# Two attention masks added by row halves, and five instruction queues in a new order

## The chip, the core and the metric

The kernel runs on one core of a Trainium2 chip. The metric is the device time of one execution in microseconds (us), the median of several executions. The core's engines are TensorE (PE in the profile, with its weight loads as PEld), VectorE (DVE), ScalarE (ACT), GpSimd (POOL), and SyncE (SP), which here only issues DMAs. Each has a queue of its own and runs it in order; they meet by semaphores.

## The reference, cut to what matters

Two transformer-like layers for 32 sequences of 256 tokens with 128 features: attention 0, eight gated experts, attention 1, and a gated FFN with block-quantised (FP4 grid) operands.

```python
# L0_attn, 16 heads of 8 features
scores = einsum('bhnd,bhmd->bhnm', q, k) / sqrt(dh)
scores = where(tril, scores, -inf)           # causal
out = softmax(scores) @ v ; out @ W_proj
# L0_ffn: 8 experts, silu(x Wg) * (x Wu), Wd, summed by routing weights
# L1_attn: ALiBi slopes, causal by -10000, s/(|s|+1), ((s+1)/2)**2, normalised
# L1_ffn: fp4(x) @ fp4(w_gate).T, fp4(x) @ fp4(w_up).T, silu * , fp4(h) @ fp4(w_down).T
```

## The kernel before

Each sequence passes through a pipeline of eight stages. One `body(i)` per engine holds the work of several sequences at different stages: `nn = i+2` (attention 0's Q and K), `nx = i+1` (its row maxima), `a0 = i` (attention 0), `f0 = i-1` (experts), `a1 = i-2` (attention 1), `t1 = i-3` (its end and the FFN's gate) and `f1 = i-4` (the FFN's end). `e3 = i+3` loads and normalises. `run_bodies` runs i from -3 to 35; the middle ones are a hardware loop of two bodies. The calls in the five `body` functions are written out by hand, and that text is the order of each queue: an engine that waits for a semaphore holds up everything that is written behind it.

Heads go in pairs: head 0 of a pair lies on rows 0 to 63 of the array, head 1 on rows 64 to 127, so that their score matmuls (`tile_position` (0,0) and (64,0)) run at the same time into two PSUM banks. Per sequence there are eight pairs in each of three ladders:

- `max_pair` (lines 477 to 496): attention 0's scores in one layout. PE writes the mask (L489) and the scores (L492, L495) into `MX`, and DVE's `read_max` (L1126) reduces them. A pair waits for the read of the one before. `max_parts`, `turn_max`, `copy_max` (ACT, L820) and SP's `stack_max` bring the maxima back as rows of Q.
- `scores0` (L516, 519, 522, all in bank `SC[1]`) and ACT's `exp_pair` (L825): attention 0's probabilities. Each pair waits for the exp of the one before.
- `scores1` (the same L519, 522, without a mask), ACT's `a1_abs` (L832) and `a1_rcp` (L838, L840), DVE's `g_pair` (L1157), ACT's `square` (L845) and POOL's `prob_pair` (L1478): attention 1's probabilities.

A mask is a matmul of an identity with a 128 x 128 triangle of -1e30, before the scores are accumulated on top of it. It uses all 128 rows, so it is one matmul of 256 columns a head, one head after the other.

The other calls of PE that come up below are `values` (L560, 128 x 32 tiles, so the array works in column tiles), `downs` (L621), `ups`, `gates`, `turn_x` (L453), `f1_turn` (L646; both share bank `MB`, so `f1_turn(1)` waits for ACT's `f1_copy_hT(0)`, L876 and 877), `f1_gate`, `route` and `turn_out` (L569, which waits for ACT's `copy_out`, L849). At the start DVE also quantises the FFN's weights (`quantise_gates`, `quantise_weights`, L982 to 999), and PE turns them (`turn_fp4_weights`).

Of the kernel before, what the change touches and what calls it, by code (L numbers as in the profile page):

```python
# [15 lines left out]
P = 128  # L16
# [54 lines left out]
def build(nc, B, x, wq0, wk0, wv0, bq0, bk0, bv0, wo0, bo0, wg, wu, wd, wr, temp,  # L71
          wq1, wk1, wv1, wo1, slopes, power, fg, fu, fd, out):
    ctx = ExitStack()
    with ctx:
# [32 lines left out]
        causalT = sb("causalT", [P, P], BF16)  # L107
        tri = sb("tri", [P, E, E])
# [88 lines left out]
        w_loaded = sem("w_loaded")  # L197
        const_ready = sem("const_ready")
# [106 lines left out]
        def _(sp):  # L305
# [13 lines left out]
            for dst, src in loads:  # L319
                sp.dma_start(dst[:], src).then_inc(w_loaded, 16)  # L320
            load_x(1)
# [68 lines left out]
            def body(i, par):  # L390
# [3 lines left out]
                if isinstance(i, int) and i == -1:  # L394
                    place_rows()
# [12 lines left out]
                if active(f1):  # L408
                    store(f1)

# [4 lines left out]
        def _(pe):  # L415
# [60 lines left out]
            def max_pair(n, par, p):  # L476
# [10 lines left out]
                for j in range(2):  # L487
                    diag = MX[:, j, 0:2 * T].rearrange("p (b k) -> p b k", k=T)[:, :, 0:P]
                    mm(diag, identb[:], causal[:, None, :].to_broadcast([P, 2, P]), start=True, stop=False,  # L489
                       skip_group_check=True)  # L490
# [16 lines left out]
            def scores(a, n, par, p, slot):  # L507
# [6 lines left out]
                if masked:  # L514
                    for j in range(2):
                        mm(o[:, j, P:BLK], identb[:], causalT[:, None, :].to_broadcast([P, 2, P]), start=True, stop=False,  # L516
                           skip_group_check=True)
# [71 lines left out]

            def route(n):  # L590
# [66 lines left out]
            def body(i, par):  # L657
                nn, nx, a0, f0, a1, t1, f1 = i + 2, i + 1, i, i - 1, i - 2, i - 3, i - 4
                odd = 1 - par
                if active(f1):  # L660
                    f1_up(f1)
                if active(a1):
                    turn_x(2, a1, MB)
                if active(f0):
                    gates(f0, 1)
# [4 lines left out]
                if active(a0):  # L670
                    scores0(a0, par, 0)
# [4 lines left out]
                if active(f0):  # L676
                    ups(f0, 1)
                if active(a1):
                    make_v("a1", a1, par)
                if active(nn):  # L680
                    make_qk("a0", nn, par)
                if active(a0):
                    scores0(a0, par, 1)
                if active(t1):
                    turn_out("a1", t1)
                if active(f0):
                    ups(f0, 2)
                if active(a0):
                    scores0(a0, par, 2)
                if active(f0):  # L690
# [5 lines left out]
                if active(a0):  # L696
                    values("a0", a0, 0)
                    scores0(a0, par, 4)
                if active(t1):
                    project("a1", t1)  # L700
                if active(a0):
                    values("a0", a0, 1)
                    scores0(a0, par, 5)
                if active(f0):
                    downs(f0, 0)
# [892 lines left out]
```

## Time and profile before

| | |
|---|---|
| median of 3 runs | 1938.81 us (1937.17 to 1941.86) |
| the profiled execution's own time | 1936.37 us |
| its span, first to last instruction | 1934.6 us |
| mean granted clock of TensorE | 0.850 of full speed |
| PE busy | 1567.3 us, 81% of the span |
| DVE busy | 1402.5 us, 72% |
| ACT busy | 1389.5 us, 72% |
| POOL busy | 796.8 us, 41% |

The busy shares are means over the whole span. One round of the loop's work (one sequence) has parts in which different engines have no gap, so the views below are of one round, from about 995 to 1050 us, and of the first 75 us. In them "x2" means that two instructions of a line are merged into one row.

### The profile page before, as it was taken

The numbers are of one execution on the slowest core, as the hardware profiler recorded it, in microseconds if no ns is written. First come the engines' busy times: TensorE is split into PE (matmuls) and PEld (weight loads), VectorE is DVE, ScalarE is ACT, GpSimd is POOL, SyncE is SP. The second block draws the span as 40 slices with busy tenths as digits, with TensorE's granted clock in tenths as the row PEclk, the third lists the DMA queues.
The fourth block names the chain that finished last, engine by engine and source line by source line (L and its number), as shares of the span: only waits on it lengthen the run. The fifth ranks groups of instructions, "written<-read, shape, count | busy, mean of one in ns | idle before, by whom it ended". The sixth has DMA issues, their size and how long they took to land. (4 is left out here: it accounts for less than half of the span.)

```text
span 1934.6 us, 40321 instructions
## 1 busy us (share of the span) xinstructions
PE 1567.3 (81%) x12813; PEld 974.1 (50%) x12813; DVE 1402.5 (72%) x3592; ACT 1389.5 (72%) x2061; POOL 796.8 (41%) x1029
## 2 busy tenths in 40 slices
PE   1577798888888898888888988888888988887644
PEld 1244455555555555555555555555555555554422
DVE  7355677777877778777777777778777777776544
ACT  3236777887877777877777778878777778777662
POOL 4033344435444444445444454444444454344311
PEclk9978887888898988888898988888988888787766
DMA  3112222221222222221222222221222222101100
GB/s 90 48 61 74 74 67 62 67 64 55 74 76 74 74 63 68 62 67 52 76 77 74 69 67 64 65 68 52 76 77 74 66 63 70 59 26 50 50 28 9
DMA packets 106086, 122.29 MB, mean 63 GB/s; under 512 B 19940, under 2 KB 89220, under 8 KB 101928
## 3 DMA queue, kind: packets, MB, share of 16 engines
q1 hardware_dynamic: 106024, 121.52, 20.6%
q8 instruction: 32, 0.52, 0.1%
q14 instruction: 30, 0.25, 0.0%
HBM read 90.79 MB, written 29.62 MB: 62 GB/s over the span
## 5 line engine op out<-in xcount | busy, mean ns | idle before, releaser
L825 ACT ACTIVATE work<-sc 128x768 f32<-128x768 f32 x256 | 207.7, 812 | 225.5 <-PE sc L522 225.4
L1126 DVE TENSOR_REDUCE mx<-max_scores 128x6 f32<-128x768 f32 x256 | 243.9, 953 | 138.2 <-PE max_scores L495 137.8
L1500 POOL TENSOR_TENSOR work<-work,wts_all 128x512 f32<-128x512 f32 x128 | 225.0, 1770 | 271.1 <-DVE work L1249 255.6
L1157 DVE SCALAR_TENSOR_TENSOR work<-sc,work 128x768 f32<-128x768 f32 x256 | 241.2, 953 | 64.4 <-ACT work L840 39.1
L1478 POOL TENSOR_SCALAR_AFFINE_SELECT work<-work 128x512 f32<-128x512 f32 x256 | 163.4, 644 | 235.5 <-ACT work L845 232.5
L832 ACT ACTIVATE work<-sc,mhalf 128x768 f32<-128x768 f32 x256 | 225.4, 892 | 42.5 <-PE sc L522 42.3
L560 PE MATMUL ot<-work,V_a 128*32 128x256 f32 (+1 forms) x4096 | 247.3, 365 | 0.1
L519 PE MATMUL sc<-QS_a,KS_a 64*128 64x256 bf16 x1024 | 155.4, 300 | 104.0 <-DVE work L1157 91.4
L1448 POOL TENSOR_SCALAR veps<-mv 128x2 f32<-128x2 f32 x128 | 29.4, 229 | 492.7 <-DVE mv L1088 489.9
L840 ACT ACTIVATE work<-work 128x768 f32<-128x768 f32 x256 | 215.8, 843 | 8.1
L838 ACT ACTIVATE work<-work 128x768 f32<-128x768 f32 x256 | 216.4, 845 | 1.1
L845 ACT ACTIVATE work<-work 128x768 f32<-128x768 f32 x256 | 209.9, 832 | 1.4 <-issue 1.1
L560 PEld LDWEIGHTS ot<-work,V_a 128*32 128x32 f32 x4096 | 114.8, 117 | 108.6 <-issue 55.3
L519 PEld LDWEIGHTS sc<-QS_a,KS_a 64*128 64x128 bf16 x1024 | 51.3, 97 | 200.9 <-DVE work L1157 122.6
L621 PE MATMUL sc<-Wd,work 128*128 128x128 f32 x1024 | 148.5, 289 | 0.7 <-DVE work L1249 0.7
L489 PE MATMUL max_scores<-causal,identb 128*128 128x256 bf16 x512 | 119.9, 324 | 33.6 <-DVE mx L1126 27.6
L611 PE MATMUL sc<-xT,Wu 128*128 128x256 f32 x512 | 141.3, 399 | 1.3 <-ACT work L871 1.0
L621 PEld LDWEIGHTS sc<-Wd,work 128*128 128x128 f32 x1024 | 124.4, 192 | 21.8 <-issue 20.9
L601 PE MATMUL sc<-xT,Wg 128*128 128x256 f32 x512 | 127.4, 394 | 2.0 <-DVE work L1157 2.0
L1455 POOL TENSOR_SCALAR xh<-x_a,mv,rstd 128x128 f32<-128x128 f32 x128 | 114.6, 901 | 15.8 <-POOL rstd L1450 15.8
L522 PE MATMUL sc<-QS_a,KS_a 64*128 64x128 bf16 x1024 | 120.8, 232 | 0.0
L807 ACT COPY xT<-mm_b 128x256 f32<-128x256 f32 x96 | 35.1, 366 | 109.4 <-PE mm_b L453 109.4
(189 smaller groups left out, 3341.1 us busy)
## 6 DMA issues: line engine op xcount, KB each, us to landing
wts_all<-wts_dram SPq DMA_DIRECT2D x32, 1024.0 KB, 5.0
parts_a<-qkp_a SPq DMA_DIRECT2D x128, 192.0 KB, 2.1
QS_a<-parts_a SPq DMA_DIRECT2D x128, 96.0 KB
KS_a<-parts_a SPq DMA_DIRECT2D x128, 96.0 KB
QS_a<-parts_a SPq DMA_DIRECT2D x128, 64.0 KB
KS_a<-parts_a SPq DMA_DIRECT2D x128, 64.0 KB
x_in<-in_x SPq DMA_DIRECT2D x32, 128.0 KB, 2.1
QS_a<-parts_a SPq DMA_DIRECT2D x128, 32.0 KB
```

Source lines behind the costliest of these rows:

```text
L519: mm(o[:, j, 0:T], k[j][:, 0:P], q[j][:], start=not masked, stop=not masked, skip_group_check=True, tile_position=(HALF * j, 0))
L560: last = mm(o[:, 0:cols], V[a][:, t, h, :], src, start=g % 2 == 0 and t == 0, stop=g % 2 == 1 and t == 1, tile_position=(0, c), skip_group ...
L621: last = mm(SC[0][:, t, 0:D], hg[:, e, t * P:(t + 1) * P], Wd[:, e, :], start=e == 0, stop=e == E - 1)
L825: A(PT["a0"][p % RING0][:], SC[1][:, :, 0:BLK], ACT.Exp, scale=DH ** -0.5).then_inc(at["a0", "p_exp"], 1)
L832: A(r, SC[(p + 1) % 2][:, :, 0:BLK], ACT.Abs, bias=mhalf[:, 0:1]).then_inc(s_abs, 1)
L838: A(r, r, ACT.Ln, bias=1.0).then_inc(s_log, 1)
L840: A(r, r, ACT.Exp, scale=-1.0).then_inc(s_rcp, 1)
L845: A(z, z, ACT.Square).then_inc(s_gg, 1)
L1126: V_.tensor_reduce(mx3[:, 2 * p:2 * p + 2, :], MX[:, :, 0:BLK].rearrange("p j (b k) -> p j b k", k=P), AX.X, ALU.max).then_inc(s_max_read, 1)
L1157: V_.scalar_tensor_tensor(PT["a1"][p % RING1][:], SC[(p + 1) % 2][:, :, 0:BLK], 0.5, rcp[p % RRING][:], ALU.max, ALU.mult).then_inc(s_g, 1)
L1478: return G.affine_select(out=z, in_=z, compare_op=ALU.is_ge, fill=fill, base=0, pattern=[[0, 2], [0, 2], [1, P]], channel_multiplier=-1)
L1500: G.tensor_tensor(z, z, wts_all[:, :, 2 * u:2 * u + 2].rearrange("p t e -> p e t"), ALU.mult).then_inc(s_weighed, 1)
```

## The change

1. Masks. The triangle and the identity are also kept with their row halves exchanged (`identb_x`, `causal_x`, `causalT_x`, six DMAs on SP in the setup). Each head adds its mask with the 64 rows of its own half, in two passes: one half of the identity over 2 x 128 columns, the other over 2 x 64 columns, since the rest of that half is not masked. That is four mask matmuls a pair in place of two, and the two heads' matmuls of a pass are in different halves of the array.
2. The five `body` functions list their calls in another order. In the setup, DVE's `split_slopes` and `quantise_gates` stand ahead of the first `norm`, and `quantise_weights` ahead of the second.
3. A function `warm` is added, and nothing calls it.

```diff
+                rows = [slice(HALF * j, HALF * (j + 1)) for j in range(2)]
+                for low, k0 in ((True, 0), (False, HALF)):
+                    for j in range(2):
+                        eye, tri_ = (identb, causal) if low == (j == 0) else (identb_x, causal_x)
+                        diag = MX[:, j, 0:2 * T].rearrange("p (b k) -> p b k", k=T)[:, :, k0:P]
+                        mm(diag, eye[rows[j], :], tri_[rows[j], None, k0:P].to_broadcast([HALF, 2, P - k0]), start=low,
+                           stop=False, skip_group_check=True, tile_position=(HALF * j, 0))
...
+                    for low, q1 in ((False, P), (True, HALF)):
+                        for j in range(2):
+                            eye, tri_ = (identb, causalT) if low == (j == 0) else (identb_x, causalT_x)
...
                 if active(a0):
                     values("a0", a0, 2)
-                if active(f0):
-                    downs(f0, 3)
-                if active(a0):
                     values("a0", a0, 3)
+                if active(a1):
+                    scores1(a1, par, 1)
```

PE in the loop, from the last rounds of `downs` to the second pair of attention 1 (`sc0`, `sc1` are the banks of `SC`; `QS_a1`, `KS_a1` belong to attention 1, `work` with `Wd` is `downs`, `ot` is `values`). Before:

```order
L621 MATMUL sc0<-Wd,work 128x128 x4
L539 ISA
L540 REGISTER_ALU
L519 MATMUL sc1<-QS_a1_1,KS_a1_1 128x256 x2
L522 MATMUL sc1<-QS_a1_1,KS_a1_1 128x128 x2
L483 ISA
L489 MATMUL max_scores<-causal,identb 128x2x128 x2
L492 MATMUL max_scores<-KS_a0_0,QS_a0_0 128x128 x2
L495 MATMUL max_scores<-KS_a0_0,QS_a0_0 128x256 x2
L560 MATMUL ot<-work,V_a0 32x256 x4
L560 MATMUL ot<-work,V_a0 32x128 x4
L621 MATMUL sc0<-Wd,work 128x128 x4
```

The same place of the change, with the last masked pair of attention 0 ahead of it:

```order
L537 MATMUL sc1<-causalT_x,identb_x 128x256
L537 MATMUL sc1<-causalT,identb 128x256
L537 MATMUL sc1<-causalT,identb 128x2x64
L537 MATMUL sc1<-causalT_x,identb_x 128x2x64
L540 MATMUL sc1<-QS_a0_1,KS_a0_1 128x256 x2
L543 MATMUL sc1<-QS_a0_1,KS_a0_1 128x128 x2
L647 MATMUL sc0<-Wd,work 128x128 x4
L560 ISA
L561 REGISTER_ALU
L540 MATMUL sc1<-QS_a1_1,KS_a1_1 128x256 x2
L543 MATMUL sc1<-QS_a1_1,KS_a1_1 128x128 x2
L581 MATMUL ot<-work,V_a0 32x256 x4
```

The last `downs` and one `max_pair` now stand ahead of attention 1's first pair, and `values` directly behind it.

ACT in the loop, around `f1_copy_hT(0)` (`hqT`; `sc0,mhalf` and `sc1,mhalf` are `a1_abs`, the last ones are pairs 6 and 7). Before:

```order
L845 ACTIVATE work<-work 128x768
L830 REGISTER_ALU
L832 ACTIVATE work<-sc1,mhalf 128x768
L830 REGISTER_ALU
L832 ACTIVATE work<-sc0,mhalf 128x768
L875 ISA
L876 COPY hqT<-mm_b 128x256
L877 COPY hqT<-mm_b 96x128
L838 ACTIVATE work<-work 128x768
```

In the change:

```order
L867 ACTIVATE work<-work 128x768
L852 REGISTER_ALU
L854 ACTIVATE work<-sc1,mhalf 128x768
L897 ISA
L898 COPY hqT<-mm_b 128x256
L899 COPY hqT<-mm_b 96x128
L867 ACTIVATE work<-work 128x768
L852 REGISTER_ALU
L854 ACTIVATE work<-sc0,mhalf 128x768
```

The copy now stands between the `a1_abs` of pair 6 and that of pair 7.

DVE in the setup, behind the bias (`x_in` with `stats` is the first sequence's `norm`, `fgu` is `quantise_gates`). Before:

```order
L1026 TENSOR_TENSOR bo<-mm_b,bo 128x128
L1084 BN_STATS stats<-x_in 128x6 x2
L1087 BN_AGGR mv<-stats 128x2
L1088 BN_AGGR mv<-stats 128x2
L1029 CAST slope_b<-slope 1x16
```

In the change, its end of the setup work that came ahead:

```order
L1017 TENSOR_TENSOR qv<-qv,qm 88x512
L1019 TENSOR_TENSOR qv<-qv,qm 88x512
L1020 TENSOR_TENSOR fgu<-qv,qsc 88x512
L1105 BN_STATS stats<-x_in 128x6 x2
L1108 BN_AGGR mv<-stats 128x2
L1109 BN_AGGR mv<-stats 128x2
```

The first `norm`, on which the first sequence's whole chain hangs, has moved behind the 18 rows of `split_slopes` and `quantise_gates`.

## Rows read from the trace of the kernel before

**Rows 1.** L820 (one a sequence) in two windows: count, first and last start.

```profile
L820 ACT COPY mT<-max_scores x23: 348/348/349, 419.6 to 1621.0; 48x256 bf16<-48x256 bf16 x23
L820 ACT COPY mT<-max_scores x30: 348/348/365, 151.3 to 1733.6; 48x256 bf16<-48x256 bf16 x30
```

**Rows 2.** Windows of one round: length, busy by engine, granted clock, DMA share, GB/s.

```profile
999.80:1018.20 18.40, 11.95 (x95) 6.22 (x95) 15.70 (x37) 18.22 (x26) 8.72 (x14) 0.80 0.14 45
1018.80:1050.00 31.20, 31.20 (x245) 21.15 (x245) 23.33 (x64) 20.60 (x32) 15.56 (x17) 0.91 0.25 77
...
1011.00:1017.80 6.80, 5.24 (x59) 2.46 (x55) 5.70 (x9) 6.74 (x11) 3.13 (x5) 1.00 0.06 19
1017.80:1024.60 6.80, 5.81 (x29) 3.44 (x30) 6.24 (x30) 6.71 (x14) 3.17 (x5) 0.50 0.01 4
```

**Rows 3.** ACT's timeline, both ends of its gapless part: start, length, idle before.

```profile
995.88 0.90 ACT L832 ACTIVATE work<-sc,mhalf 128x768 f32<-128x768 f32 x1 [0.63 <-PE sc L522]
...
997.68 0.84 ACT L840 ACTIVATE work<-work 128x768 f32<-128x768 f32 x1
999.08 0.59 ACT L849 COPY ots_a<-ot 128x512 f32<-128x512 f32 x1 [0.55 <-PE ot L560]
999.82 0.90 ACT L832 ACTIVATE work<-sc,mhalf 128x768 f32<-128x768 f32 x1 [0.15 <-PE sc L522]
...
1016.64 1.68 ACT L832 ACTIVATE work<-sc,mhalf 128x768 f32<-128x768 f32 x2
1018.21 0.38 ACT L876 COPY hqT<-mm_b 128x256 f32<-128x256 f32 x1
```

**Rows 4.** PE's timeline: the wait ahead of its gapless part.

```profile
1018.79 0.90 PE L646 MATMUL mm_b<-ident,hq 128*128 128x128 f32 x3 [1.67 <-ACT hqT L877]
```

**Rows 5.** PE's timeline around masks, scores, `downs` and `values`.

```profile
989.91 0.39 PE L516 MATMUL sc<-causalT,identb 128*128 128x256 bf16 x2
990.23 0.28 PE L519 MATMUL sc<-QS_a,KS_a 64*128 64x256 bf16 x2
990.35 0.22 PE L522 MATMUL sc<-QS_a,KS_a 64*128 64x128 bf16 x2
990.50 1.16 PE L621 MATMUL sc<-Wd,work 128*128 128x128 f32 x8
991.50 0.38 PE L489 MATMUL max_scores<-causal,identb 128*128 128x256 bf16 x2
991.81 0.23 PE L492 MATMUL max_scores<-KS_a,QS_a 48*128 48x128 bf16 x2
991.88 0.27 PE L495 MATMUL max_scores<-KS_a,QS_a 48*128 48x256 bf16 x2
...
995.41 0.28 PE L519 MATMUL sc<-QS_a,KS_a 64*128 64x256 bf16 x2
```

**Rows 6.** Setup: DVE's timeline.

```profile
10.70 0.13 DVE L1029 CAST slope_b<-slope 1x16 bf16<-1x16 f32 x1
...
19.70 0.48 DVE L1096 SCALAR_TENSOR_TENSOR qkr_a<-max_scores,bq,qkp_a 128x256 f32<-128x256 f32 x1
...
22.48 0.65 DVE L982 TENSOR_REDUCE qmax<-fgu 88x32 f32<-88x512 f32 x1
...
28.59 5.68 DVE L984 TENSOR_SCALAR qsc<-qmax 128x22 f32<-128x22 f32 x1
...
38.41 0.06 DVE L1060 MEMSET y<- 128x1 f32 x1
```

**Rows 7.** Setup and first sequences: PE's timeline.

```profile
42.42 0.69 PE L453 MATMUL max_scores<-ident,xh 128*128 128x128 f32 x2 [1.76 <-DVE y L1067]
...
47.49 0.61 PE L489 MATMUL max_scores<-causal,identb 128*128 128x256 bf16 x2 [1.84 <-DVE qkr_a L1097]
48.03 0.29 PE L492 MATMUL max_scores<-KS_a,QS_a 48*128 48x128 bf16 x2
...
73.04 0.64 PE L516 MATMUL sc<-causalT,identb 128*128 128x256 bf16 x2
```

More of the change, by code:

```diff
@@ L486, in max_pair @@
                 k = [KS["a0"][par][half[j], p] for j in range(2)]
[L487 to L490, printed above, removed]
+                if p == 0 and isinstance(n, int) and n == 0:
+                    pe.wait_ge(exchanged, 16 * 6)
+                rows = [slice(HALF * j, HALF * (j + 1)) for j in range(2)]
[5 more added lines that the diff above has]
+                           stop=False, skip_group_check=True, tile_position=(HALF * j, 0))
                 for j in range(2):
@@ L588, in project, with warm @@
                 last.then_inc(at[a, "projected"], 1)
+            def warm(k):
+                for _ in range(k):
+                    mm(MX[:, 1, BLK:BLK + P], identb[:], causalT[:], start=True, stop=True, skip_group_check=True)
             def route(n):
@@ L663, in body @@
                     turn_x(2, a1, MB)
-                if active(f0):
-                    gates(f0, 1)
+                if active(t1):
+                    values("a1", t1, 2)
+                if active(a0):
+                    scores0(a0, par, 0)
                 if active(a1):
@@ L701, in body @@
                 if active(a0):
+                    scores0(a0, par, 4)
                     values("a0", a0, 1)
+                if active(nx):
+                    max_pair(nx, odd, 0)
+                if active(a0):
                     scores0(a0, par, 5)
@@ L705, in body @@
                     downs(f0, 0)
+                    downs(f0, 1)
                 if active(nx):
-                    max_pair(nx, odd, 0)
+                    max_pair(nx, odd, 1)
                 if active(a0):
@@ L747, in body @@
                 if active(nx):
-                    max_pair(nx, odd, 4)
+                    max_pair(nx, odd, 5)
                 if active(a1):
                     scores1(a1, par, 5)
+                if active(nx):
+                    max_pair(nx, odd, 6)
+                if active(a1):
+                    values("a1", a1, 0)
                 if active(a0):
@@ L902, in body @@
                 if active(a0):
+                    exp_pair(a0, 3)
                     exp_pair(a0, 4)
@@ L920, in body @@
                     a1_rcp(a1, 2)
+                    square(a1, 0)
+                    a1_abs(a1, 3)
+                    a1_rcp(a1, 3)
                     square(a1, 1)
[L922 removed]
+                    a1_abs(a1, 4)
                     square(a1, 2)
[L924 to L925 removed]
+                    a1_rcp(a1, 4)
+                    a1_abs(a1, 5)
                 if active(t1):
@@ L928, in body @@
                 if active(a1):
-                    a1_rcp(a1, 4)
-                    a1_abs(a1, 5)
-                    square(a1, 3)
+                    a1_rcp(a1, 5)
                 if active(a0):
@@ L1288, in body @@
                 odd = 1 - par
+                if isinstance(i, int) and i == -3:
+                    split_slopes()
+                if isinstance(i, int) and i == -3:
+                    quantise_gates()
                 if active(f1):
@@ L1400, in body @@
                     f1_residual(f1)
-                if isinstance(i, int) and i == -3:
-                    split_slopes()
-                if isinstance(i, int) and i == -3:
-                    quantise_gates()
-                if isinstance(i, int) and i == -2:
-                    quantise_weights()
-                if isinstance(i, int) and i == -2:
-                    scale_weights()
             run_bodies(dve, body)
```

209 lines of the change are left out of this document (101 added, 108 removed).

## The prediction

> **What bounds the kernel now.** The busy shares of the page (81% PE) do not tell what sets the pace, so I looked for one round first. The copy of the maxima runs once a sequence: 23 of them lie between 419.6 and 1621.0 us, which is 22 rounds of 54.61 us, and from 151.3 to 1733.6 us there are 29 intervals [rows 1]. So 29 rounds of nearly one length make up over four fifths of the time, and a saving per round counts 29 times.
>
> Then the windows of one round show two parts [rows 2]. From 999.8 to 1018.2 ACT is busy 18.22 of 18.40 us, while PE has only 11.95 us of work: ACT sets the pace. From 1018.8 to 1050.0 PE is busy 31.20 of 31.20 us and ACT 20.60. The timelines show where the one hands over to the other. PE ends its last long wait (1.67 us) at 1018.79, when ACT has copied `hqT` for `f1_turn(1)` [rows 4]. PE then has no gap until attention 1's first score pair, which starts at 995.41 in the round shown, so at 1050.02 in the next [rows 5]. ACT answers with `a1_abs(0)` and its Ln and Exp, waits 0.55 us for `copy_out`, since that needs the `values` behind this pair on PE, and has `a1_abs(1)` at 999.82 [rows 3]. From there it works without a gap to the copy of `hqT` at 1018.21 [rows 3]. The round is this circle: PE's head 31.2 us (1018.8 to 1050.0), the handover 4.4 us (995.41 to 999.82), ACT 18.4 us (999.82 to 1018.21), and 0.6 us from its copy to PE: 54.6 us. DVE and POOL are on it only where they pass work on.
>
> **The change, part by part.**
>
> ACT's part. The order rows show `a1_abs` of pair 7 behind the copy of `hqT` instead of ahead of it. The two last `a1_abs` take 1016.64 to 1018.21, so one takes 0.79 us [rows 3]: **-0.79**. All else ahead of the copy is the same work in another order. Its feeders: `scores1(7)` now stands ahead of `f1_turn(0)` and waits for `g_pair(5)`, but about 2 us of PE and DVE work follow that Ln and Exp, against about 3.5 us that ACT has to do before it wants the copy. I count no new gap.
>
> PE's head. The order of a pair with a mask reads: two masks from 989.91, scores at 990.23, second scores at 990.35, next work at 990.50 [rows 5]. Two matmuls one in each row half over 256 columns take 0.12 us together (990.23 to 990.35), over 128 columns 0.07 us (991.81 to 991.88) [rows 5]. Two full-height masks of 256 columns take 0.32 us up to the scores; two times 0.12 of it is columns, and 0.08 us is left for the passage from the full array to row halves. A new mask costs 0.12 + 0.07 = 0.19 us, which is 0.05 less in columns, and needs no passage between mask and scores. It can need one ahead of it. Walking through PE's list, with each call as full array, column tiles (`values`) or row halves, I count 54 passages in a whole round before and 40 now, and in the head 29 and 24. The head holds nine masked pairs now: 9 x -0.05 = -0.45, and 5 x -0.08 = -0.40. But the head also takes in more: the fourth `downs` (one takes 1.00 us, 990.50 to 991.50 [rows 5]) and `max_pair(1)` at its new size (0.12 + 0.07 + 0.07 + 0.12 = 0.38 us). Sum: **+0.53**. Where PE waits (the rest of the round) cheaper masks buy nothing.
>
> That price of two extra matmuls is read from rows where the two halves run together. The Trainium skill, TensorEngine Tiling, section Instruction Overhead, says that each matmul has about 60 cycles of overhead; as an estimate from that page, two more a pair would cost 50 ns at full clock if nothing hid them, which would eat the 0.05 us of columns and make the head +0.98. The rows show no such cost for a 128-column pair, so the sum does not use it.
>
> The handover. Behind `scores1(0)` there are now only the two `values` and then `scores1(1)`; `downs(3)` and two `max_pair` are gone from there. So `copy_out` waits for ACT itself: `a1_abs(0)` 0.47 us after the pair, its Ln and Exp done 2.64 us later (997.68 + 0.84 - 995.88), and from `copy_out` to `a1_abs(1)` 0.74 us, which is 3.85 us against 4.41 [rows 3, 5]: **-0.56**.
>
> The circle by rows: -0.79 + 0.53 - 0.56 = **-0.82 us a round**. Costed at nothing in it: `turn_out` of attention 1 now ahead of `scores0(1)`, with `copy_out` ahead of `exp_pair(0)`. It is covered by `ups(1)`; without that cover it would cost the 0.59 us of the copy [rows 3]. The later `split` of attention 1 on DVE delays SP's row copies by under 1 us; they have about 2 us of slack before `scores1(0)`, and beyond that each us is one on the round.
>
> The clock. From 1017.8 to 1024.6 the granted clock is 0.50 while PE holds 5.81 us of work [rows 2], of which the head's dense start is most: at full clock that work takes half, so this stretch costs the circle up to 2.9 us. It comes after PE's wait of 1.67 us. In the new order I get 1.2 us for that wait, and the head arrives earlier in such a stretch or after it. The bounds are 0 and -2.9 us; nearest to the row is that most of the stretch stays, so I take **-0.5**.
>
> The round becomes 54.6 - 1.3 = 53.3 us, and 29 of them give -38 us.
>
> The setup. The first `norm` now waits for `split_slopes` and `quantise_gates`, which run from 10.70 to 19.70: +9.0 us on the first sequence's chain. `quantise_weights` (22.48 to 38.41, with one 5.68 us instruction beside POOL's clears [rows 6]) then starts later, and the second `norm`, which was ahead of it, behind. If that one instruction shrinks, the second `turn_x` moves from 42.42 to about 50, else to 55 [rows 6, 7]. The ladder of eight `max_pair` runs at half clock there, with 0.54 us for two masks (47.49 to 48.03 [rows 7]); about 0.25 us less each gives 2 us back. `scores0` of the first sequence, at 73.04 [rows 7], also waited for the third `turn_x` until now, which stands behind it in the new list. I get +3 us there, between 0 and +9, and -3 us from the cheaper masks in the two sequences after it, where nothing fills PE. Net 0, from -3 to +9.
>
> Sum: the profiled execution's own time of 1936.4 (span 1934.6) - 38 = 1898.7. The median of the runs shown is 2.4 us above that execution, so the forecast for the median is **1901 us**.
>
> **The rivals.**
>
> Deeper gain. The head no longer meets the half-clock stretch. For it: the circle is shorter and PE's wait ahead of the head smaller. Against: a wait stays there. Price: 54.6 - 0.82 - 2.9 = 50.9 us a round, 29 x -3.7 = -108, so 1831 us; half of that relief gives 1873.
>
> Nothing is left. In the new list `route` stands behind the eighth `max_pair`, so ACT's exp for the routing comes later; from 1011.0 to 1017.8 the clock is full now [rows 2]. If it is half there, I get 1.0 us of wait on ACT, and the rows' -0.82 is gone: 1939 us, with the setup 1936 to 1948. For it: PE is busy only 5.24 of 6.8 us there, and the change takes mask work out of it. Against: the stretch is full now.
>
> Slower, by one mechanism: the clock falls in the ACT part and stays down longer. If the half clock reaches from there and covers 3.4 us more of the head than now, that is 1.7 us more on PE: -0.8 + 1.0 + 1.7 = +1.9 a round, 29 times +55, so 1994 us. It decides once more than 0.8 us a round comes back, which is 1.6 us more of the head at half clock. The Trainium skill speaks for this one: TensorE: Matmul & The Clock Gate, section HAM oscillation, says that a PE which idles between bursts is set back to half clock and starts the next burst cold. The trace agrees in that its half-clock window begins in PE's wait [rows 2, 4]; it does not show how far the clock would fall with less work between the waits.
>
> That the change does nothing of what it says is ruled out for the masks by the order rows; a mask that is no cheaper would leave the head at +1.4 and the round near 54.6.
>
> **How the numbers follow.** Forecast (own range 1880 to 1925) 0.47; deeper gain 0.25; nothing left 0.12; slower 0.16. Within 0.3% (about 6 us) is what a measurement of this kernel can't tell from no change. So faster 0.72, same 0.12, slower 0.16. The range for 8 in 10 goes from 1840, into the deeper gain, to 1950, which takes in the setup's worst and the start of the slower case.
>
> **What would show it.** Right: rounds of 52.5 to 54 us; a masked pair of `scores0` with 0.19 us from mask to scores; `copy_out` with no wait behind `a1_rcp(0)`; ACT gapless from `a1_abs(1)` to the first `hqT` copy in about 17.6 us; PE gapless in the head; first `scores0` near 76 us. Wrong: a new wait in the head (`turn_out`, `scores1(0)` on its rows), `route_exp` waiting over 0.5 us, rounds that stay at 54.6, or another share of half clock.

## The result and the profile after

| | before | after |
|---|---|---|
| median | 1939.03 us (1937.17 to 1941.86, 4 runs) | 1927.24 us (1924.03 to 1928.93, 4 runs) |
| profiled execution, own time | 1936.37 us | 1928.93 us |
| its span | 1934.6 us | 1927.2 us |
| mean granted clock of TensorE | 0.850 | 0.785 |
| PE busy | 1567.3 us | 1566.5 us |

The ratio is 0.9936, with a 95% interval from 0.9918 to 0.9954: 12 us faster where 38 were forecast. PE is as busy as before although its masks have fewer columns, and its clock is lower. Both say where to look.

First the round, by ACT's copy of the maxima (count, durations in ns, first and last start), here L842:

```profile
L842 ACT COPY mT<-max_scores x22: 382/384/386, 413.2 to 1560.0; 48x256 bf16<-48x256 bf16 x22
L842 ACT COPY mT<-max_scores x30: 359/383/386, 148.9 to 1723.8; 48x256 bf16<-48x256 bf16 x30
```

(1560.0 - 413.2) / 21 = 54.61 us: to the hundredth the round of before [rows 1]. All 29 intervals from 148.9 to 1723.8 have a mean of 54.31 us (54.56 before, by the same rows), so what there is of a gain lies at the two ends. The single starts show the way into the round, here of the change, then of the kernel before:

```profile
71.76 0.36 ACT L842 COPY mT<-max_scores 48x256 bf16<-48x256 bf16 x1 [18.04 <-PE max_scores L520]
...
251.05 0.36 ACT L842 COPY mT<-max_scores 48x256 bf16<-48x256 bf16 x1
304.30 0.38 ACT L842 COPY mT<-max_scores 48x256 bf16<-48x256 bf16 x1
358.71 0.38 ACT L842 COPY mT<-max_scores 48x256 bf16<-48x256 bf16 x1
413.21 0.38 ACT L842 COPY mT<-max_scores 48x256 bf16<-48x256 bf16 x1
467.77 0.38 ACT L842 COPY mT<-max_scores 48x256 bf16<-48x256 bf16 x1
522.36 0.38 ACT L842 COPY mT<-max_scores 48x256 bf16<-48x256 bf16 x1
```

```profile
310.85 0.35 ACT L820 COPY mT<-max_scores 48x256 bf16<-48x256 bf16 x1
365.09 0.35 ACT L820 COPY mT<-max_scores 48x256 bf16<-48x256 bf16 x1
419.58 0.35 ACT L820 COPY mT<-max_scores 48x256 bf16<-48x256 bf16 x1
```

The intervals of the change are 53.25, 54.41, 54.50, 54.56, 54.59. The first is no full round: the FFN's end gets its first sequence only at its close, as its first `f1_turn(1)` is at 302.53 us:

```profile
302.53 0.90 PE L672 MATMUL mm_b<-ident,hq 128*128 128x128 f32 x3 [0.71 <-ACT hqT L899]
```

From 54.41 on, what the intervals lack to 54.61 halves each time (0.20, 0.11, 0.05, 0.02). The kernel before comes to it in the same way behind its first such turn: 54.24 and 54.49 by the rows, then 54.56 and 54.62. A schedule whose sum is simply smaller would start at its length and stay there. Both kernels are drawn to one length, and the changed one has no full round near the forecast 53.3.

The windows of one round say by what. The first and third are the head (`f1_turn(1)` to `scores1(0)`) and the rest of the round, the second is the half-clock part of the head, the fourth the whole half-clock stretch around it, the last a full-clock stretch. Columns are as in the windows of before; the number behind POOL's "(x...)" is the granted clock.

```profile
1012.10:1043.60 31.50, 31.50 (x280) 22.96 (x281) 23.84 (x63) 21.46 (x33) 16.18 (x17) 0.90 0.23 76
1012.10:1018.30 6.20, 6.20 (x31) 3.82 (x32) 5.00 (x22) 6.12 (x12) 1.73 (x4) 0.50 0.01 4
1043.60:1066.70 23.10, 16.87 (x154) 9.63 (x154) 18.78 (x49) 21.23 (x32) 8.88 (x14) 0.62 0.19 57
...
994.40:1018.30 23.90, 19.77 (x128) 11.49 (x129) 19.22 (x54) 22.53 (x37) 10.59 (x18) 0.50 0.13 39
1018.40:1048.90 30.50, 28.53 (x306) 21.00 (x304) 23.27 (x58) 19.96 (x29) 14.35 (x14) 1.00 0.28 91
```

From 994.4 to 1018.3 the clock is 0.50 (1.2 GHz) without a break, then 1.00 for the 30.5 us shown. Before, two stretches of 6.8 us a round were at half clock, of which one began in the wait ahead of the head and the stretch before it was full [rows 2]. The other one of before:

```profile
1004.20:1011.00 6.80, 5.43 (x30) 3.10 (x30) 5.57 (x13) 6.74 (x10) 4.78 (x9) 0.51 0.09 29
```

Now nearly all of ACT's part runs with PE at half clock, and the head begins as before with about 6 us of it.

ACT's part, from its own timeline:

```profile
989.46 0.90 ACT L854 ACTIVATE work<-sc,mhalf 128x768 f32<-128x768 f32 x1 [0.63 <-PE sc L543]
...
992.01 0.57 ACT L871 COPY ots_a<-ot 128x512 f32<-128x512 f32 x1
992.48 0.90 ACT L854 ACTIVATE work<-sc,mhalf 128x768 f32<-128x768 f32 x1
...
1008.13 0.37 ACT L829 COPY xT<-mm_b 128x256 f32<-128x256 f32 x1 [0.53 <-PE mm_b L462]
...
1009.84 0.27 ACT L884 ACTIVATE eneg<-mm_b,ntinv 128x16 f32<-128x16 f32 x1 [0.59 <-PE mm_b L619]
...
1011.52 0.37 ACT L898 COPY hqT<-mm_b 128x256 f32<-128x256 f32 x1
```

`copy_out` has no wait any more, as forecast. From `a1_abs(1)` to the copy of `hqT` it takes 1011.52 - 992.48 = 19.04 us, not 17.6 and not the 18.4 of before [rows 3]: it waits 0.53 us for `turn_x(1)` and 0.59 us for `route`, both PE work at half clock. PE around the head:

```profile
1012.10 0.90 PE L672 MATMUL mm_b<-ident,hq 128*128 128x128 f32 x3 [0.71 <-ACT hqT L899]
...
1042.07 0.28 PE L537 MATMUL sc<-causalT_x,identb_x 64*128 64x256 bf16 x1
...
1042.25 0.27 PE L540 MATMUL sc<-QS_a,KS_a 64*128 64x256 bf16 x2
...
1042.51 1.16 PE L647 MATMUL sc<-Wd,work 128*128 128x128 f32 x8
1043.60 0.28 PE L540 MATMUL sc<-QS_a,KS_a 64*128 64x256 bf16 x2
```

The wait ahead of the head is 0.71 us (1.67 before [rows 4]). The masks of a pair take 0.18 us to the scores (0.32 before [rows 5]) and the pair 0.44 us to the next work (0.59). The step on the masks is as forecast.

In the setup, PE's second `turn_x` and its first sequence:

```profile
49.65 0.66 PE L462 MATMUL max_scores<-ident,xh 128*128 128x128 f32 x2 [6.01 <-issue]
...
54.69 0.39 PE L505 MATMUL max_scores<-causal,identb 64*128 64x256 bf16 x1 [1.84 <-DVE qkr_a L1118]
```

It is 7.2 us later than before (42.42 [rows 7]), where about 50 us was forecast. The first `scores0` is at 77.4 us (near 76 forecast).

### The profile page after: what moved, and what is told of

Read it like the earlier page. It is cut to its first block and busy times, and to the rows that moved or that the text cites. A ratio compares the mean times of both kernels' runs of the same rounds, so it can differ in the third digit from the quotient of the medians.

```text
span 1927.2 us, 42365 instructions
## 1 busy us (share of the span) xinstructions
PE 1566.5 (81%) x13837; PEld 1048.5 (54%) x13837; DVE 1397.5 (73%) x3592; ACT 1392.5 (72%) x2061; POOL 808.9 (42%) x1029
## 5 line engine op out<-in xcount | busy, mean ns | idle before, releaser
L1521 POOL TENSOR_TENSOR work<-work,wts_all 128x512 f32<-128x512 f32 x128 | 220.0, 1738 | 203.5 <-DVE work L1270 202.0
L581 PE MATMUL ot<-work,V_a 128*32 128x256 f32 (+1 forms) x4096 | 256.1, 381 | 35.2 <-POOL work L1499 34.7
L581 PEld LDWEIGHTS ot<-work,V_a 128*32 128x32 f32 x4096 | 123.2, 122 | 145.6 <-issue 111.6
L1485 POOL TENSOR_TENSOR xb<-x_in,bo 128x256 f32<-128x256 f32 x32 | 25.8, 807 | 296.8 <-DVE x_a L1205 296.8
L505 PE MATMUL max_scores<-causal,identb 64*128 64x256 bf16 (+1 forms) x512 | 112.6, 311 | 35.1 <-DVE mx L1147 33.1
L1469 POOL TENSOR_SCALAR veps<-mv 128x2 f32<-128x2 f32 x128 | 46.0, 360 | 223.8 <-DVE mv L1109 216.0
L647 PE MATMUL sc<-Wd,work 128*128 128x128 f32 x1024 | 139.2, 284 | 0.7 <-DVE work L1270 0.7
L1476 POOL TENSOR_SCALAR xh<-x_a,mv,rstd 128x128 f32<-128x128 f32 x128 | 126.6, 995 | 15.8 <-POOL rstd L1471 15.8
L543 PE MATMUL sc<-QS_a,KS_a 64*128 64x128 bf16 x1024 | 128.7, 247 | 0.0
L505 PE MATMUL max_scores<-causal_x,identb_x 64*128 64x256 bf16 (+1 forms) x512 | 110.8, 311 | 0.0
```

Of the source, the lines that this page charges most:

```text
L505: mm(diag, eye[rows[j], :], tri_[rows[j], None, k0:P].to_broadcast([HALF, 2, P - k0]), start=low, stop=False, skip_group_check=True, tile_ ...
L581: last = mm(o[:, 0:cols], V[a][:, t, h, :], src, start=g % 2 == 0 and t == 0, stop=g % 2 == 1 and t == 1, tile_position=(0, c), skip_group ...
L647: last = mm(SC[0][:, t, 0:D], hg[:, e, t * P:(t + 1) * P], Wd[:, e, :], start=e == 0, stop=e == E - 1)
L1521: G.tensor_tensor(z, z, wts_all[:, :, 2 * u:2 * u + 2].rearrange("p t e -> p e t"), ALU.mult).then_inc(s_weighed, 1)
```

## The experiments

Two measures serve below. **The round** is from the copies of the maxima. **The head** (H) and **the rest** (R) of a round are the two windows used above. Lost to the clock is a window's length times (1 - its clock), so H at full clock for the kernel after is 31.50 - 0.10 x 31.50 = 28.35, and before 31.22 - 0.09 x 31.22 = 28.4. Half clock a round is twice what is lost. Each ratio is to the kernel before on the same chip, whose median lies between 1935.95 and 1939.47 us, so runs are compared by their ratios: 0.001 is 1.9 us.

**The masks alone (e1).** Old order, new masks.

```diff
-                    mm(diag, identb[:], causal[:, None, :].to_broadcast([P, 2, P]), start=True, stop=False,
+                        mm(diag, eye[rows[j], :], tri_[rows[j], None, k0:P].to_broadcast([HALF, 2, P - k0]), start=low,
```

> The old order with the new masks (identity and triangle in row halves, six more DMAs in the setup). Theory A, the clock holds the round: the rounds stay at 54.6 us whatever PE's head saves, and only the first sequences, which are slower there, shorten: 1930 to 1937 us, with more half clock per round than before. Theory B, the circle's rows add up and the new order has new waits that ate them: the head saves 9 x 0.05 + 4 x 0.08 = 0.8 us a round, so rounds of 53.8 and about 1912 us.

**The order alone (e2).** The changed kernel with the old masks, so the same lines the other way round.

> The new order with the old masks. Theory A (the clock holds the round): rounds of 54.6 again and 1930 to 1942 us, since the setup costs 7 us and the early rounds give it back. Theory B (the new order has waits that ate the gain): rounds about 0.9 us longer than those of the changed kernel, 55.5, and about 1953 us.

Measured: masks alone 1928.65 us (ratio 0.9957, 0.9939 to 0.9976), order alone 1937.37 us (1.0008, 0.9998 to 1.0018). So the masks alone give 8 of the 12 us, and the order alone nothing. A round of each, head and rest, masks first:

```profile
1007.99:1038.13 30.14, 30.14 (x263) 21.23 (x263) 23.16 (x61) 20.62 (x32) 15.06 (x16) 0.91 0.26 79
1038.13:1062.65 24.52, 17.57 (x170) 10.13 (x169) 19.67 (x50) 22.01 (x33) 9.63 (x16) 0.70 0.17 53
```

```profile
964.14:995.52 31.38, 31.38 (x260) 21.62 (x261) 24.55 (x66) 21.36 (x33) 15.03 (x17) 0.95 0.24 76
995.52:1018.76 23.24, 17.79 (x142) 8.86 (x141) 18.12 (x46) 21.23 (x32) 8.89 (x14) 0.63 0.18 56
```

The masks take 1.1 us out of the head (31.22 before) and the rest grows by 1.1, from 23.38 to 24.52. The order alone costs the head 1.4 us at full clock (29.8 against 28.4). Half clock a round rises from 13.6 us to 20.5 in both. And both hold the round at 54.61 us, as theory A said (masks alone are a little under its range of times); the order-alone kernel comes to it from above, with intervals of 55.42, 55.02, 54.83, 54.72 and 54.66 us.

**Filler matmuls (e3 to e6).** The theory was then that the clock takes the gain. Fillers, 128 columns of bf16 that nobody reads, keep PE busy in its longest waits. In the changed kernel there are 38 a round:

```diff
+            def warm(bank, k):
+                for _ in range(k):
+                    mm(bank[:, 0:P], identb[:], causalT[:], start=True, stop=True, skip_group_check=True)
...
+                    warm(MB, 8)
                     turn_out("a0", a0)
+                    warm(MB, 6)
                     turn_normalised("a0", a0)
+                    warm(OT, 8)
                     project("a0", a0)
+                    warm(OT, 3)
                     turn_x(3, t1, MB)
+                    warm(OT, 5)
                     scores1(a1, par, 5)
+                    warm(OT, 8)
                     values("a1", a1, 0)
```

> The changed kernel, with 38 extra matmuls a round (128 bf16 columns each, result never read) where PE waits in the part that ACT paces: 8 ahead of attention 0's turn_out, 6 ahead of turn_normalised, 8 ahead of project, 3 ahead of turn_x(3), 5 ahead of scores1(5), 8 ahead of values(0) of attention 1. The work that counts is unchanged and PE has more to do. Theory A (the clock holds the round): half clock shrinks from 24 us of each 54.6, and the round falls to 51 to 53 us: 1830 to 1885 us. Theory B (waits, not the clock): no gain, and a loss of up to 0.5 us a round where a filler is in the way: 1927 to 1942 us.

The same in the kernel before, in its own waits (`turn_normalised`, `scores1(3)`, `make_v`, `max_pair(5)`; 35 fillers):

> The kernel before, with 35 extra matmuls of the same kind a round where its PE waits: 10 ahead of turn_normalised of attention 0, 14 ahead of scores1(3), 8 ahead of make_v, 3 ahead of max_pair(5). Theory A (the clock holds the round): its half clock of 13.7 us a round shrinks, and the round falls by up to the 2.9 us that the half clock costs the head: 1855 to 1910 us. Theory B: no gain, 1939 to 1955 us.

And those 35 in the masks-alone kernel, the 38 in the order-alone kernel:

> The old order, new masks, and the 35 extra matmuls that the kernel before had with old masks (1929.85 us, rounds of 54.51 on average). Clock theory: with the hold on the round loosened, the masks' saving in the head (0.8 us a round by my rows) shows: rounds of 53.7 and about 1906 us. If the new order is what the fillers need, the masks alone give nothing: 1922 to 1930 us.

> The new order, old masks, with the 38 extra matmuls that gave 1885.26 us with the new masks. Clock theory with a saving from both parts: the masks are worth 16 x 0.05 + 6 x 0.08 in the head's share of it, about 0.9 us a round, so rounds of 53.7 and about 1912 us. If the order did it all: 1885 to 1890 us.

| kernel | median us | ratio, interval | round us | half clock a round | mean clock |
|---|---|---|---|---|---|
| before | 1939.03 | | 54.61 | 13.6 | 0.850 |
| after | 1927.24 | 0.9936, 0.9918 to 0.9954 | 54.61 | 23.9 | 0.785 |
| before, filled | 1929.85 | 0.9967, 0.9952 to 0.9982 | 53.7 to 55.3 | 9.7 | 0.884 |
| masks alone, filled | 1930.47 | 0.9954, 0.9938 to 0.9971 | 54.6 | 17.1 | 0.832 |
| order alone, filled | 1929.89 | 0.9958, 0.9941 to 0.9974 | 54.61 | 7.9 | 0.901 |
| after, filled | 1885.26 | 0.9733, 0.9715 to 0.9752 | 52.06 / 53.75 | 10.2 | 0.883 |

The filled kernel before repeats six unequal rounds, and they too have a mean of 54.61 us, (1619.0 - 636.0) / 18:

```profile
L829 ACT COPY mT<-max_scores x19: 347/348/349, 636.0 to 1619.0; 48x256 bf16<-48x256 bf16 x19
```

Only the kernel with both parts leaves the old round, and it gains 39 us over the changed kernel (0.9936 to 0.9733). Its time is at the upper end of what the clock theory gave, that of masks alone, filled, at the upper end of no gain; the other two lie outside both of their ranges. One round of the one that gained, head and rest, and below it one of the order-alone kernel with the same fillers:

```profile
990.14:1020.37 30.23, 30.17 (x280) 21.99 (x281) 24.17 (x67) 21.36 (x33) 16.20 (x17) 0.94 0.24 79
1020.37:1042.21 21.84, 15.71 (x193) 9.71 (x192) 17.97 (x43) 21.09 (x32) 8.89 (x14) 0.91 0.20 60
```

```profile
960.45:993.21 32.76, 32.76 (x259) 22.58 (x259) 24.84 (x70) 21.46 (x33) 15.00 (x17) 0.91 0.23 73
993.21:1015.04 21.83, 16.75 (x180) 9.32 (x179) 17.14 (x40) 21.08 (x32) 8.87 (x14) 0.91 0.20 60
```

The rest falls to 21.84 us in both (to 22.13 in the other of the filled kernel's two rounds, whose head is 31.62): that is what the new order is worth when PE's clock is high there, 1.5 us less than before. ACT then has no gap from `a1_abs(1)` to the copy of `hqT`, 1041.63 - 1023.85 = 17.78 us:

```profile
1023.85 0.90 ACT L860 ACTIVATE work<-sc,mhalf 128x768 f32<-128x768 f32 x1
...
1041.63 0.37 ACT L904 COPY hqT<-mm_b 128x256 f32<-128x256 f32 x1
```

In the changed kernel as it is, 1.26 of these 1.5 us come back (23.10). In the order-alone kernel all of the 1.4 us that fillers take from the rest come back in the head (32.76 against 31.38), whose loss to the clock goes from 1.6 to 2.9 us.

**More fillers (e8).** 106 a round, in eight places.

> The changed kernel with 106 extra matmuls a round instead of 38, at eight places of the part that ACT paces. Clock theory: the remaining 10 us of half clock a round shrink, and the round falls from 52.8 to about 52: 1860 to 1880 us. If the fillers already do all they can, they only stand in the way: 1886 to 1900 us.

1904.21 us (0.9815, 0.9798 to 0.9832) with the clock at 0.925 and rounds of 52.2 to 56.5 us. A higher clock than with 38, and slower, beyond both ranges. The rest is at its 21.83 us in nearly every round, so no filler delays ACT's part; what grows is the head, to between 30.4 and 34.7 us. In the longest PE stands idle for 1.95 us ahead of `gates`, for nothing that the profile shows:

```profile
1169.72 2.79 PE L627 MATMUL sc<-xT,Wg 128*128 128x256 f32 x8 [1.95 <-issue]
```

Why it does so there stays open.

**No masks at all (e7).** Attention 0's masks left out (so its output is not causal), all else as in the changed kernel.

```diff
-                        mm(diag, eye[rows[j], :], tri_[rows[j], None, k0:P].to_broadcast([HALF, 2, P - k0]), start=low,
-                           stop=False, skip_group_check=True, tile_position=(HALF * j, 0))
```

> The changed kernel without any causal mask in attention 0 (so its attention 0 is not causal, and the output differs from the reference). That takes another 0.19 us from each of 16 pairs, 1.7 us of it in the head. Clock theory: the round stays at 54.6 us, or falls off to the next step below; at 54.6 the time is 1915 to 1927 us. Plain sum of rows: rounds of 52.9 and about 1878 us.

1906.04 us (0.9827, 0.9811 to 0.9844): the rounds stay at 54.6 for a while and then wander from 52.5 to 54.6. The nine masked pairs of the head alone hold 9 x 0.18 = 1.6 us of masks, 47 us over 29 rounds, of which 21 are seen. The time lies between the 1915 us of a held round and the 1878 of the plain sum.

**ACT's waits (e9).** `turn_x(1)` and `route` earlier.

```diff
                     max_pair(nx, odd, 6)
+                    turn_x(1, a0, MB)
                     values("a1", a1, 0)
-                    turn_x(1, a0, MB)
+                    route(a0)
                     max_pair(nx, odd, 7)
-                    route(a0)
```

> The changed kernel with turn_x(1) ahead of values(a1,0) and route ahead of the eighth max_pair again, as in the kernel before; this takes away the two waits of ACT (0.53 us before copy_xT(1), 0.59 us before route_exp) that made its part 19.0 us and not 17.6. Theory 'ACT's waits are the loss': the round falls by up to 1.1 us to 53.5, 29 times that is -32 us, so about 1895 us. Rival 'the round is held by the granted clock': the round stays at 54.61 us, the 1.1 us come back as a wait elsewhere or as more half clock, and the time is 1925 to 1931.

1932.89 us (0.9976, 0.9964 to 0.9987). Only half of the edit's aim was met, since `turn_x(1)` now waits on PE for ACT's other copy into `xT`, and `route` with it. Waits over four rounds (total, times, longest), PE's and then ACT's:

```profile
PE mm_b L462 <- ACT xT L829: 5.3, 4, 1.3
```

```profile
ACT eneg L884 <- PE mm_b L619: 2.5, 4, 0.6
```

ACT's wait for `turn_x(1)` is gone, that for `route` is still 0.6 us, and a new one of 0.4 us stands ahead of the copy of `hqT`. So this run does not test the 1.1 us by themselves; what it does show is a round that stays at 54.6 us.

**ACT's term undone (e11).** `a1_abs(7)` ahead of the copy of `hqT` again.

```diff
+                    a1_abs(a1, 7)
                     f1_copy_hT(f1, 0)
                     square(a1, 5)
-                    a1_abs(a1, 7)
```

> The changed kernel with a1_abs(7) ahead of f1_copy_hT(0) on ACT again; this undoes the -0.79 us a round of my sum and nothing else. Theory of my prediction (each us on the circle counts one for one): the round grows by 0.79 to 55.4 us, so +23 us, 1950. Rival 'the round is held by the granted clock': PE waits 0.8 us more ahead of f1_turn(1), the round stays at 54.61 us, the time within 4 us of 1927.

1931.14 us (0.9966, 0.9956 to 0.9976): 4 us more by the times and 6 by the ratios, and not 23. The copies of the maxima of these two, earlier route first:

```profile
L842 ACT COPY mT<-max_scores x22: 377/378/378, 417.0 to 1563.3; 48x256 bf16<-48x256 bf16 x22
```

```profile
L842 ACT COPY mT<-max_scores x22: 367/367/368, 416.5 to 1562.8; 48x256 bf16<-48x256 bf16 x22
```

Both are 54.59 us a round over these 21, and 54.61 where they are steady. In the second, rounds of 54.28 and 54.95 us alternate, with rests of 23.4 and 23.9 us (23.1 in the changed kernel) and heads of 30.9 and 31.05 (31.5): what the undone term adds on ACT, the head gives up in half clock.

**The setup (e10).** DVE's `split_slopes`, `quantise_gates`, `quantise_weights` and `scale_weights` at the end of their bodies again.

```diff
-                if isinstance(i, int) and i == -3:
-                    quantise_gates()
                 if active(f1):
                     f1_product(f1)
...
                     f1_residual(f1)
+                if isinstance(i, int) and i == -3:
+                    quantise_gates()
```

> The changed kernel with the setup work of VectorE (split_slopes, quantise_gates, quantise_weights, scale_weights) at the end of the bodies again, as before. The second turn_x came 7.2 us later in the changed kernel (49.6 against 42.4). Theory 'the setup's delay is in the time one for one': second turn_x back at 42 to 43 us, first copy of the maxima at 66 and not 72, the loop unchanged at 54.6 us a round, so 1920 to 1922 us. Rival 'the first rounds took it back already': these two early rounds of 38 us grow to 42, and the time is 1925 to 1930.

1924.06 us (0.9931, 0.9908 to 0.9953), 3 us less than the changed kernel by the times and 1 by the ratios, which their intervals don't separate. The second `turn_x` is at 44.83 us and the first copy at 67.0.

**Earlier route and setup in the filled kernel (e12), and there the setup alone (e13):**

> The changed kernel with the 38 filler matmuls a round of the faster variant (1885 us), route and turn_x(1) early, and VectorE's setup work at the end of the bodies. If ACT's two waits are on the path once the clock no longer holds the round, the round falls from 52.84 to about 52.2 (-20 us) and the setup gives up to 6 us: 1860 to 1870 us. Rival: with fillers those waits are only passed on to another feeder, and only the setup shows: 1879 to 1886 us.

> The filled variant of the changed kernel (1885 us, rounds of 52.06 and 53.75 us) with VectorE's setup work at the end of the bodies. e12 had this and the earlier route and lost all of the gain. If the earlier route was to blame there (PE waits up to 1.9 us for the copy of xT before turn_x(1)), the rounds stay at 52.8 us and the setup gives 3 us as it did without fillers: 1879 to 1884 us. Rival: where in the first rounds the clock's stretches fall decides, and rounds of 54.61 us come back with a small shift of the start: 1925 to 1938 us.

With both, 1938.16 us (0.9999, 0.9987 to 1.0010): the whole gain of the fillers is gone, and that of the change too, and the round is (1567.4 - 420.3) / 21 = 54.62 us. Of e12, the copies of the maxima, the two windows, and the longest of PE's waits:

```profile
L848 ACT COPY mT<-max_scores x22: 377/377/378, 420.3 to 1567.4; 48x256 bf16<-48x256 bf16 x22
```

```profile
965.25:995.64 30.39, 30.39 (x281) 22.16 (x281) 23.75 (x66) 21.37 (x33) 16.20 (x17) 0.94 0.26 79
995.64:1019.62 23.98, 16.98 (x192) 10.71 (x192) 18.10 (x46) 21.36 (x32) 8.89 (x14) 0.80 0.18 55
```

```profile
PE mm_b L462 <- ACT xT L835: 7.3, 4, 1.9
```

With the setup alone 1882.36 us (0.9710, 0.9694 to 0.9726), 3 us below the filled kernel, which again their intervals don't separate. So the calls moved forward did it, and not the start. The filled kernel has no such wait ahead of `turn_x(1)`, which makes it the likely cause; no run moves `turn_x(1)` or `route` alone.

**The filled kernel's own bounds (e14, e15).** `square(4)` moved behind the copy of `hqT`; and ten more fillers directly ahead of `f1_turn(1)`. The second's fillers reset part of the bank in which `values` of attention 1 is summing, so that part of its sum is lost; instructions and waits stay.

```diff
-                    square(a1, 4)
                     a1_abs(a1, 6)
                     f1_copy_hT(f1, 0)
+                    square(a1, 4)
```

```diff
+            def warm_ot(k):
+                for _ in range(k):
+                    mm(OT[:, T:T + P], identb[:], causalT[:], start=True, stop=True, skip_group_check=True)
...
+                    warm_ot(10)
                     f1_turn(f1, 1)
```

> The filled variant with square(4) of attention 1 moved on ACT from ahead of a1_abs(6) to behind f1_copy_hT(0), into the part of the round in which ACT has time. ACT has no gap there (18.1 us from a1_abs(1) to the copy). If ACT's part is on the path the round falls by up to 0.8 us to 52.0: -20 us, 1862 to 1870. Rival: PE's head starts 0.8 us earlier in the half-clock stretch and half or all of it comes back: 1875 to 1886.

> The filled variant with ten more filler matmuls directly ahead of f1_turn(1), in PE's wait of 1.0 to 1.3 us there. On average 4.9 us of PE's head ran at half clock in it, which costs 2.4 us a round. If that wait brings the half clock on, the head's part at half clock goes below 2 us and the round to about 51.4 us: 1840 to 1850 us. Rival: the stretch comes from the waits further ahead, and the time stays at 1880 to 1888, or the fillers get in the way by their own 0.5 us: up to 1900.

The first: 1888.69 us (0.9743, 0.9727 to 0.9760), no gain, as its rival said. In a round of 53.8 us the rest is down to 21.2 us and the head up to 32.5. The second: 1866.04 us (0.9625, 0.9609 to 0.9642), between the two expectations; the head's time at half clock falls from 4.9 to 1.1 us on average and the head from 31.0 to 30.0, while the half clock of the rest rises from 5.5 to 6.7 us and the rest from 22.0 to 22.4. The round is 52.3 us on average.

**The best versions (e16, e17).** The same ten fillers with `start=False`, so that all sums are kept, and the setup back; then 18 more fillers in the 0.5 us waits of the ladder.

> The fillers of e15 written so that they leave the sums of values(a1) alone, and VectorE's setup work at the end of the bodies. If e15's time was that of its clock and not of a changed sum, the round is again 52.2 us and the setup gives 3 us: 1860 to 1866 us. Rival: the gain was an accident of e15: 1880 to 1884 us as with the setup alone.

> e16 with 18 more filler matmuls in PE's waits of about 0.5 us ahead of scores1(4), max_pair(4), (5) and (6). If the half clock that is left (8 us a round, most of it in ACT's part) comes from these waits, the mean clock rises from 0.90 to above 0.93, ACT's waits in its part shrink and the round falls to about 51.5: 1838 to 1850 us. Rival: the fillers (0.05 us each at full clock) push the ladder of score pairs by what they last, and the time goes up to 1865 to 1885 us, as with the 106 fillers of e8.

1863.28 us (0.9612, 0.9596 to 0.9628), as expected, and 1861.32 us (0.9598, 0.9582 to 0.9614), not the 1838 to 1850 hoped for and not separated from the first: both beat the kernel before by 4%, with rounds of 52.3 us on average. A round of each, head and rest:

```profile
979.16:1009.15 29.99, 29.00 (x279) 21.50 (x280) 24.10 (x67) 21.39 (x33) 16.21 (x17) 1.00 0.25 80
1009.15:1031.93 22.78, 17.74 (x202) 11.72 (x202) 18.72 (x48) 21.41 (x32) 8.89 (x14) 0.82 0.19 58
```

```profile
982.42:1012.62 30.20, 30.20 (x279) 22.03 (x280) 24.19 (x67) 21.35 (x33) 16.17 (x17) 0.94 0.24 80
1012.62:1034.46 21.84, 15.99 (x221) 10.76 (x220) 18.36 (x45) 21.09 (x32) 8.87 (x14) 1.00 0.21 62
```

With the clock at 1.00 in the head, PE has gaps of 1 us there (29.00 busy of 29.99). With it at 1.00 in the rest, the rest is 21.84 us again: that is ACT's work (21.09 busy), and a higher clock does not shorten it. The second kernel has rounds with no half clock at all. The heads of two of them, and the rest of the first:

```profile
721.04:751.08 30.04, 29.01 (x281) 21.50 (x282) 24.06 (x67) 21.36 (x33) 16.15 (x17) 1.00 0.27 81
751.08:772.90 21.82, 16.02 (x221) 10.75 (x220) 18.42 (x45) 21.09 (x32) 8.87 (x14) 1.00 0.21 62
772.90:803.57 30.67, 29.07 (x280) 21.49 (x281) 24.79 (x68) 21.35 (x33) 16.17 (x17) 1.00 0.26 79
```

These rounds take 51.86 and 52.50 us, like the mean. So it is no longer the half clock that sets their length: PE is busy 29.0 us of such a head and waits 1.0 to 1.6, of it 0.6 us for ACT's copy of the maxima and 0.3 to 0.4 for DVE. It fits that the higher clock of the last kernel (0.94 for 0.90) brings nothing clear of noise.

## Why the prediction was wrong, step by step

The sign was right, and 1927 lies in the range of 1840 to 1950, but the forecast missed two thirds of the way: -12 us, not -38. What came is the rival in which nothing is left of the rounds' gain, though its time, 1936 to 1948, is missed as well, since the ends of the run gained. The step that failed is ACT's part, put at -0.79 us a round with no new wait: it grew by 0.6 us instead, as two of its feeders now run on PE at half clock. And the clock, put at -0.5, took more than before.

- **Two parts of a round, handing over at `f1_turn(1)` and `scores1(0)`.** Right. Every kernel here is read by it.
- **The head, +0.53.** Forecast 31.75, measured 31.50. At full clock the order costs 1.4 us (forecast 1.0 for `downs` and about 0.6 for `max_pair(1)` with old masks) and the masks give back 1.0 in the old order and 1.4 in the new (29.8 to 28.4), where 0.45 + 0.40 was forecast. Both terms had the right sign, and the masks' was too small; together they are about 0 and not +0.53.
- **ACT's part, -0.79, and the handover, -0.56.** Together -1.35 on the rest. At a clock of 0.91 the rest is 21.84, which is -1.54, and ACT's part takes 17.78 us: the mechanism and the size are right there. In the changed kernel the clock is 0.62 in the rest, and the rest is 23.10: -0.28. The handover is 1043.60 to 1047.09, 3.49 us, better than the 3.85 forecast; ACT's part is the term that failed, 19.04 us for 17.6, by waits of 0.53 us for `turn_x(1)` and 0.59 us for `route`. The prediction named the second, with a price of 1.0 us, and gave it a chance of 0.12, because the stretch ahead of the head was at full clock then [rows 2]. That was the error: it took the clock of that stretch as given, and either part of the change by itself more or less doubles the half clock of the rest (7.9 us to 14.7 and 17.2, from the windows of masks alone and order alone).
- **The clock, -0.5.** Wrong in sign. The head's share of half clock stayed (6.3 us for 5.6) and the rest's grew from 7.9 us to 17.6 (each is length x 2 x (1 - clock), from the windows). Worked out with the measured parts: head 28.4 + its loss 3.1 + rest 21.84 = 53.3, and 1.26 on top for the rest at half clock gives 54.6. That the first sum is the forecast round is partly luck: its head is 0.25 us longer than forecast and its rest 0.2 us shorter.
- **The setup, 0.** Right within its range of -3 to +9: `turn_x` +7.2 us, first copy +5.5, and the next two intervals 8 us shorter. Putting it back gives 1 to 3 us, which is not clear of noise.

Where the gain lies, by the copies: +5.5 us up to the first (66.3 to 71.8), -7.9 in the two intervals behind it (to 148.9 and 151.3), and -7.4 in the 29 that follow, of which -4.1 are the first three, while the pipeline still fills, and -3.3 the last two, as the loop runs out. That puts the last copy 9.8 us earlier; the profiled span is 7.4 us shorter, so the work behind that copy takes 2.4 us more. The prediction counted 29 rounds of nearly one length; 24 of them are, and those give nothing.

**The slower rival** had the right mechanism (half clock reaching from ACT's part into the head) and the wrong price: the stretch grew towards ACT's side, not into the head. The Trainium skill, TensorE: Matmul & The Clock Gate, section HAM oscillation, ties half clock to a PE that idles between bursts; the runs agree: with work put into the waits of the changed kernel, the half clock of a round went from 23.9 to 10.2 us and the time down by 39 us.

**Held at 54.61 us.** Eleven kernels of one order or the other, with the old masks or the new, with and without fillers, have this round, the filled kernel before as a mean of six (the others are before, masks alone, order alone, after, earlier route, setup back, `a1_abs(7)` back, masks alone and order alone with fillers, and the filled kernel with the earlier route). Their heads are between 30.1 and 32.8 us and their rests between 21.8 and 24.5. What one part saves the other has lost: when the rest is shorter, the head starts earlier in a half-clock stretch and has more of it. An us earlier at half clock is half an us lost, which fits the halving of the deviations in the first full rounds. Shown is the exchange (order alone with and without fillers; `a1_abs(7)`; `square(4)`). Why the stretches of the clock repeat at just this length, and why the filled kernel with both parts escapes while that with a 1.9 us wait does not, stays open; no run tells it. Head and rest, each worked out at full clock, add up to 50.2 us (28.35 + 21.84), but this is no length that a round reaches: where the clock is full in both, PE meets other waits in the head and the round is 51.9 to 52.5 us.

## What to carry to other kernels

Where PE waits in one part of a loop and is the bound in another, cheaper or moved PE work need not be neutral in the waiting part, as masks alone and order alone show here: check the granted clock by stretch, and price the next feeders of the waiting engine at both levels of the clock, since the level seen in a stretch is a result of the schedule and not a property of the place. A round that keeps its length to the hundredth under quite different edits, and approaches it by halving steps, was here held by something outside the sum; then single terms can't be measured by the time, only by windows. Work put into PE's waits got one kernel out of it and three others not, and ten more directly ahead of the dense part gave another 1%, where the 68 more that e8 put elsewhere lost as much.

## What the runs showed of the hardware beside that

- 38 small matmuls that nobody reads made the changed kernel 39 us faster, 106 only 23 us, and 35 of the same kind the kernel before 6 us (by the ratios).
- A pair of mask matmuls in the two row halves takes 0.12 us for 256 columns and 0.06 to 0.07 for 128, together and at full clock; no extra for the doubled number of matmuls shows in these rows.
- A matmul with `start=True` in one half of a bank disturbed a sum under way in the other half of it; with `start=False` it did not, at the same time per round (52.3 us on average). The Trainium skill, PSUM — Partial Sum Buffer, section The four PSUM rules, says that such a start clears the written marks over the whole bank, in the quadrants of 32 partitions that it writes; that agrees with what the two kernels gave.
